# One transformer block on one core: the last of 128 expert slots without its expert part

### What is the reference?

```python
xn = _layernorm(x)                                  # x: 1 x 2048 x 512
out = x + attention(xn) + ffn(xn)

# attention: 8 heads of 64; q and k become bits (+1/-1), v goes through a sigmoid
sim  = einsum('bhtk,bhjk->bhtj', qb, kb)
attn = softmax(where(causal, sim, -inf))
xo   = einsum('bhtj,bhjv->bhtv', attn, vb)          # then emb1 * xo + emb0 * (1 - xo)

# ffn: each of the 2048 tokens goes to 4 of 64 experts, and to all of the shared part
_, topk_idx = top_k(logits + router_bias, 4)
hw  = silu(flat @ Wg[e]) * (flat @ Wu[e]) * combine[:, e]     # 512 -> 128, for the chosen experts
out = sum_e hw @ Wd[e]                                        # 128 -> 512
for i in range(2):                                  # shared part, 512 -> 512 -> 512
    out = out + (silu(flat @ Sg[i]) * (flat @ Su[i])) @ Sd[i]
```

### What was edited?

With 2048 tokens of 4 experts each and 64 experts, at most (8192 + 64 * 127) // 128 = 127 slots hold a token. The constant `FULL` is that number. The expert side now runs over slots 0 to 126: the weight load, the gather, the splits, the transposes, both products, the copy and the store of slot 127 are gone, and `y_dram` has 127 blocks. The shared unit of slot 127 stays. All of it lies in the unrolled steps and behind them; the loop is the same. The waits behind the loop count to `FULL`.

```diff
+FULL = (K * N + E * (P - 1)) // P
...
-        y_dram = nc.dram_tensor("y_dram", [SLOTS * P, D], F32, kind="Internal").ap()
+        y_dram = nc.dram_tensor("y_dram", [FULL * P, D], F32, kind="Internal").ap()
...
 # sync queue
-                if not isinstance(s, int) or s + 4 < SLOTS:
+                if not isinstance(s, int) or s + 4 < FULL:
                     sp.wait_ge(edn_low, s + 1)
                     load_expert(s + 4, f % 4)
...
                 if isinstance(s, int) and s == SLOTS - 1:
-                    sp.wait_ge(edn_low, SLOTS)
-                    sp.wait_ge(eup_low, SLOTS)
+                    sp.wait_ge(edn_low, FULL)
+                    sp.wait_ge(eup_low, FULL)
...
-            sp.wait_ge(y_ok, SLOTS)
-            sp.dma_start(y_slots[SLOTS - 1], ysb[:, (SLOTS - 1) % 2, :]).then_inc(y_out[(SLOTS - 1) % 2], 16)
...
 # ScalarE
+                expert = not isinstance(s, int) or s < FULL
-                more = not isinstance(s, int) or s + 1 < SLOTS
+                more = not isinstance(s, int) or s + 1 < FULL
                 if more:
                     expert_high(s + 1, f + 1, UP, eup_exp, gu_ps[0])
-                silu(0, s)
+                if expert:
+                    silu(0, s)
...
                 silu(1, s)
-                hidden_high(0, s)
+                if expert:
+                    hidden_high(0, s)
...
             act.activation(td[:, 0:1], td[:, 9:10], ACT.Exp)
             hidden_high(1, SLOTS - 1)
-            rows_out(SLOTS - 1, SLOTS - 1)
...
 # TensorE
-                pe.wait_ge(x_low, s + 1)
-                pe.wait_ge(eup_low, s + 1)
-                up(0, s, xT_r[:, f % 2], ew_r[f % 2])
+                expert = not isinstance(s, int) or s < FULL
+                if expert:
+                    pe.wait_ge(x_low, s + 1)
+                    pe.wait_ge(eup_low, s + 1)
+                    up(0, s, xT_r[:, f % 2], ew_r[f % 2])
...
-                if not isinstance(s, int) or s + 1 < SLOTS:
+                if not isinstance(s, int) or s + 1 < FULL:
                     transpose_tokens(s + 1, f + 1)
...
-                transpose_hidden(0, s)
+                if expert:
+                    transpose_hidden(0, s)
...
-            down_expert(SLOTS - 1, SLOTS - 1)
             transpose_hidden(1, SLOTS - 1)
             down_shared(SLOTS - 1, SLOTS - 1, NT - 1)
```

More of the change, by code:

```diff
@@ L459, in _ @@
             sp.wait_ge(part_out, 16 * NT)
-            sp.wait_ge(y_out[0], 16 * SLOTS // 2)
-            sp.wait_ge(y_out[1], 16 * SLOTS // 2)
+            sp.wait_ge(y_out[0], 16 * ((FULL + 1) // 2))
+            sp.wait_ge(y_out[1], 16 * (FULL // 2))
             sp.wait_ge(sh_ps, SLOTS)
@@ L532, in step @@
                 s = base + f
-                if f and (not isinstance(s, int) or s + 3 < SLOTS):
+                if f and (not isinstance(s, int) or s + 3 < FULL):
                     pool.wait_ge(gt_ps, s)
@@ L538, in _ @@
             slot_steps(step, lambda n: own.loop(n, NS, 1))
-            pool.wait_ge(edn_low, SLOTS)
-            pool.wait_ge(eup_low, SLOTS)
+            pool.wait_ge(edn_low, FULL)
+            pool.wait_ge(eup_low, FULL)
             for hh in range(2):
@@ L545, in _ @@
                 pool.wait_ge(other_half, hh + 1)
-            pool.wait_ge(y_out[0], 16 * SLOTS // 2)
-            pool.wait_ge(y_out[1], 16 * SLOTS // 2)
+            pool.wait_ge(y_out[0], 16 * ((FULL + 1) // 2))
+            pool.wait_ge(y_out[1], 16 * (FULL // 2))
             def rows_of(n):
@@ L760, in step @@
                 silu(1, s)
-                hidden_high(0, s)
-                if f == NS - 1 and more:
+                if expert:
+                    hidden_high(0, s)
+                if f == NS - 1 and (not isinstance(s, int) or s + 1 < SLOTS):
                     tile_high(i + 1)
@@ L767, in _ @@
             hidden_high(1, SLOTS - 1)
-            rows_out(SLOTS - 1, SLOTS - 1)
[L771 to L775, removed]
+            act.wait_ge(edn_low, FULL)
+            act.wait_ge(eup_low, FULL)
+            act.wait_ge(gt_ps, FULL)
+            act.wait_ge(y_ps, FULL)
+            act.wait_ge(gu_ps[0], FULL)
             act.wait_ge(gu_ps[1], SLOTS)
-            act.wait_ge(x_low, SLOTS)
+            act.wait_ge(x_low, FULL)
             def values_high(m, hh):
@@ L808, in part @@
                         if m == 0:
-                            act.wait_ge(y_out[0], 16 * SLOTS // 2)
-                            act.wait_ge(y_out[1], 16 * SLOTS // 2)
+                            act.wait_ge(y_out[0], 16 * ((FULL + 1) // 2))
+                            act.wait_ge(y_out[1], 16 * (FULL // 2))
                             act.wait_ge(part_out, 16 * NT)
@@ L1017, in step @@
                     down_shared(s - 1, f - 1, i)
-                transpose_hidden(0, s)
+                if expert:
+                    transpose_hidden(0, s)
             slot_steps(step, lambda n: pe.Fori(1, 1 + n))
-            down_expert(SLOTS - 1, SLOTS - 1)
             transpose_hidden(1, SLOTS - 1)
             down_shared(SLOTS - 1, SLOTS - 1, NT - 1)
-            pe.wait_ge(x_low, SLOTS)
-            pe.wait_ge(h_ok[0], SLOTS)
+            pe.wait_ge(x_low, FULL)
+            pe.wait_ge(h_ok[0], FULL)
             pe.wait_ge(h_ok[1], SLOTS)
-            pe.wait_ge(hT_low[0], SLOTS)
+            pe.wait_ge(hT_low[0], FULL)
             pe.wait_ge(hT_low[1], SLOTS)
-            pe.wait_ge(y_ok, SLOTS)
+            pe.wait_ge(y_ok, FULL)
             pe.wait_ge(sh_read, NT)
@@ L1354, in step @@
                 s = base + f
-                more = not isinstance(s, int) or s + 1 < SLOTS
+                expert = not isinstance(s, int) or s < FULL
+                more = not isinstance(s, int) or s + 1 < FULL
                 if more:
                     expert_low(s + 1, f + 1, UP, eup_exp, eup_low)
-                hidden(0, s, f)
+                if expert:
+                    hidden(0, s, f)
                 if f:
@@ L1365, in step @@
                 hidden(1, s, f)
-                hidden_low(0, s)
+                if expert:
+                    hidden_low(0, s)
                 if f == NS:
```

### What does the profiler show before the change?

One profiled execution on the slowest core, in us unless ns is written; L12 is line 12 of the kernel. 1 busy time (PEld: TensorE's weight loads), 2 busy tenths in 40 slices (PEclk: granted clock), 3 DMA queues, 4 the chain that ended last, 5 costly groups with the idle time before them and its releaser, 6 DMA issues.

```text
span 1155.4 us, 23388 instructions
## 1 busy us (share of the span) xinstructions
PE 1100.5 (95%) x7090; PEld 896.3 (78%) x7090; DVE 927.0 (80%) x1872; ACT 883.7 (76%) x1574; POOL 334.1 (29%) x348
## 2 busy tenths in 40 slices
PE   7999888689999999999999999999998999999998
PEld 5787666579999999999999999999974555555555
DVE  7569999578878878887888788878866777887877
ACT  5674766677777777777777777777769999999997
POOL 3000001233333333333333333332305888710000
PEclk9999999899999999999999999999999999999999
DMA  7831114697888888878888988898859999921401
GB/s 293 280 122 38 37 37 128 232 378 271 290 303 299 269 309 295 292 271 313 298 290 279 307 297 280 293 300 305 273 190 234 158 156 146 146 55 46 138 1 37
DMA packets 97408, 250.92 MB, mean 217 GB/s; under 512 B 11600, under 2 KB 32208, under 8 KB 96976
## 3 DMA queue, kind: packets, MB, share of 16 engines
q1 hardware_dynamic: 77904, 195.77, 49.8%
q0 software_dynamic: 19456, 54.54, 19.2%
HBM read 190.96 MB, written 59.31 MB: 217 GB/s over the span
## 4 chain that ended last, share of the span: by engine, by line
PE 73%; DVE 12%; ACT 7%; DMA 3%; issue 3%; SPq 1%; ACTq 0%; DVEq 0%
PE psum L835 59%; PE psum L963 5%; PE psum L1048 4%; ACT ph L803 3%; PE psum L976 2%; ACT pf L801 2%; DVE reg_c L1152 2%; DVE mraw L1133 2%; DMA sraw<-wshared 2%; DVE mix_r L1142 1%; DMA k_dram<-bits 1%; DVE reg_b L1255 1%; PE psum L874 1%; DVE reg_b L1254 1%; DMA reg_b<-x 1%
## 5 line engine op out<-in xcount | busy, mean ns | idle before, releaser
L1297 DVE TENSOR_TENSOR ew_r<-eraw,ew_r 128x1024 fp32r<-128x1024 f32 (+1 forms) x256 | 245.1, 958 | 80.1 <-ACT ew_r L696 69.2
L835 PE MATMUL psum<-ew_r,xT_r 128*128 128x256 f32 x1536 | 215.9, 290 | 8.2 <-issue 8.2
L517 POOL COPY idx_now<-table 128x1 uint32 (+1 forms) x128 | 73.6, 575 | 502.9 <-DVE chosen L1318 336.5
L835 PE MATMUL psum<-ph,v_r 128*65 128x512 f32 (+3 forms) x640 | 217.7, 389 | 0.5
L696 ACT ACTIVATE ew_r<-eraw 128x1024 fp32r<-128x1024 f32 (+1 forms) x256 | 215.7, 843 | 2.8 <-issue 2.8
L1411 DVE TENSOR_TENSOR pl<-pf,ph 128x1024 fp32r<-128x1024 f32 (+1 forms) x160 | 176.3, 1118 | 51.3 <-ACT ph L803 48.4
L835 PE MATMUL psum<-sw_r,xst_r 128*128 128x256 f32 x1536 | 216.6, 291 | 0.6
L835 PEld LDWEIGHTS psum<-ew_r,xT_r 128*128 128x128 f32 x1536 | 192.2, 191 | 20.0 <-issue 8.4
L835 PEld LDWEIGHTS psum<-sw_r,xst_r 128*128 128x128 f32 x1536 | 193.2, 192 | 2.0 <-DVE sw_r L1302 2.0
L801 ACT ACTIVATE pf<-psum 128x1024 f32<-128x1024 f32 (+1 forms) x160 | 154.3, 979 | 13.4 <-PE psum L1048 12.7
L725 ACT ACTIVATE h_r<-psum 128x128 fp32r<-128x128 f32 x256 | 71.1, 278 | 121.3 <-PE psum L976 121.3
(11 more groups left out here) (166 smaller groups left out, 1618.3 us busy)
## 6 DMA issues: line engine op xcount, KB each, us to landing
eraw<-wexperts SPq DMA_DIRECT2D x128, 768.0 KB, 7.0
y_dram<-ysb SPq DMA_DIRECT2D x128, 256.0 KB, 5.4
sraw<-wshared SPq DMA_DIRECT2D x8, 768.0 KB, 8.2
v_dram<-vals SPq DMA_DIRECT2D x4, 1040.0 KB, 5.2
vraw<-v_dram SPq DMA_DIRECT2D x8, 520.0 KB, 7.7
reg_b<-x SPq DMA_DIRECT2D x4, 1024.0 KB, 9.2
xn_dram<-reg_b SPq DMA_DIRECT2D x4, 1024.0 KB, 4.8
xT_dram<-xnT SPq DMA_DIRECT2D x16, 256.0 KB, 4.3
```

The lines of the kernel that those rows point to most:

```text
L517: own.step(pool.tensor_copy(idx_now[:, r:r + 1], table[:, bass.ds(s, 1)]))
L835: mm = pe.matmul(dst, lhs[a], rhs[b], start=first and n == 0, stop=last and n == 2)
L1297: dve.tensor_tensor(ew_r[f % 2][:, 1, cols], eraw[:, f % 4, cols], as_f32(ew_r[f % 2][:, 0, cols]), ALU.subtract).then_inc(done, 1)
```

### What were the times without the change?

| what | value |
|---|---|
| median of three runs | 1156.36 us (1153.14 to 1156.81) |
| the profiled execution's own time | 1157.14 us |
| its span in the trace | 1155.4 us |
| mean granted TensorE clock | 0.985 |
| busy, share of the span | PE 95%, PEld 78%, DVE 80%, ACT 76%, POOL 29% |
| chain that ended last, by engine | PE 73%, DVE 12%, ACT 7%, DMA 3%, issue 3% |

### What was expected?

TensorE was taken as the bound at the hand-over to attention; removed work less returning latency brought the last product, and likewise the keys' load, 1.45 us forward, so the end about 1.5 us: 1154.9 us, range 1151.8 to 1157.5.

### Faster or slower?

The edit hardly moved the run time (-0.28%).

The changed kernel took 1153.72 us, the median of 20 runs (1150.84 to 1159.52), against 1157.71 us for the kernel before (20 runs, 1153.06 to 1161.08): a ratio of 0.9972 with an interval of 0.9959 to 0.9985, or 3.2 us less (1.7 to 4.7). A second series of 12 runs gave 0.9993 (0.9978 to 1.0008), or 0.8 us less (2.5 less to 0.9 more). The profiled execution took 1155.37 us with a span of 1153.6 us and a mean granted clock of 0.980.

A forecast was written before the change was run, and what follows sets the result against it.

The forecast's parts named there:

- missing 768 KB load and gather: Weights and rows of the removed expert part: the prediction gave the 768 KB load slack, so only TensorE's work counts.
- The step on TensorE's work: Hand-over from slot loop to attention: less TensorE work, minus returning latency, starts the last product 1.45 us earlier, near 862.2.
- The first terms: Last two slots: transposes (0.35 us), up matmuls (1.52 us) and a down product leave; 1.0 us transpose-to-matmul latency returns, 0.74 idle.
- The first half of slot 127's shared unit: Slot 127, behind slot 126's down product: this half should finish about 1.0 us earlier.
- ScalarE's table load: Ahead of the last hidden copy: the 1.28 us load, which filled a pause before, now delays that copy.
- The loads for attention: Behind slot 125's store: the keys, first of the group, go out about 855.4 instead of 856.86, 1.45 us earlier.
- the scores wait for the values: Start of attention: the first scores wait for the first values as well, whose load group goes out 1.45 us earlier.
- attention itself is untouched: Behind the hand-over: attention stays as it was, so the end moves by about 1.5 us.
- a slower outcome: Attention's first 100 us: extra waits lower the clock from 0.98 by 0.06, costing 6 us, giving 1161 us; slower had chance 0.05.

### Why the prediction came true in its sum, and where its terms were off

The main cause of the gain is that TensorE has less to do in the last two slots: the last product of the slot stage starts 10.31 us behind slot 126's up product instead of 12.12, 1.81 us earlier, in both traces of the changed kernel alike. A kernel without three expert parts bears this out: each further slot without its expert part took TensorE 2.46 us instead of 4.92, and the kernel was 4.7 us faster (3.0 to 6.5). Leaving out only the transfers of three slots, with all work on the engines kept, gave a ratio of 1.000 (0.9985 to 1.0014) and first scores 14.29 us behind slot 126's up product, as in the kernel before (14.30), so the missing 768 KB load and gather are not the cause. With the rows' store at its old size the ratio was still 0.998 (0.9966 to 0.9994).

- The prediction was 1154.9 us, about 1.5 us less than before, most likely within 0.3%. The measured ratio was 0.9972 (0.9959 to 0.9985), 3.2 us less, and in a second series 0.9993 (0.9978 to 1.0008), 0.8 us less: about twice and half of what was foretold. In the traces 1.4 us are left of the gain where attention's first weighted sum starts. That this meets the foretold 1.5 us is partly luck: TensorE's last product gained 0.36 us more than foretold, and 0.42 us that were not foretold were lost to the clock. What lies behind that point took 283.7 to 284.9 us in the eight profiled executions of the two kernels and their variants, in no order that goes with the change; it goes with the granted clock of the first 8 us there, 0.85 in the shortest and 0.66 and 0.67 in the two longest.
- The step on TensorE's work had the right mechanism and a size that was too small: the last product was to start 1.45 us earlier and started 1.81 us earlier. The first terms fitted: slot 126's down product moved from 6.44 to 5.47 us behind its up product, 0.97 us, where 1.0 us was foretold, and the 0.74 us pause ahead of it came as foretold. The miss lies behind it: counted on the clock of the kernel before, the last product was foretold for 862.2 us and came at 861.85 (10.31 behind 851.54). The first half of slot 127's shared unit was not the reason: its up product came 0.90 us earlier (6.26 us behind slot 126's up product instead of 7.16), where about 1.0 us was foretold. From there to the last product, through ScalarE's table load, it took 4.05 us instead of 4.96, where the foretold places leave 4.5 (862.2 less 857.7, that up product's 858.70 in the kernel before less the 1.0): the prediction named only the load's 1.28 us in this stretch and set the whole some 0.45 us too long.
- ScalarE's table load did come onto the path. It took 1.28 us, and the copy ran only at 860.67 us, although its transpose had begun at 859.63. With the load moved behind the copy, the last product and the scores both came 0.66 us earlier. The Trainium skill (ScalarE: Activation LUTs, section "What ACT_TABLE_LOAD costs") gives about 1283 ns for the load and about 1380 ns of drain for each switch to a different set. The trace agrees on the load; a drain shows at this load in none of the eight executions: the Exp starts 1.29 or 1.30 us behind the start of the load (859.26 to 860.56 here), and the load 0.01 to 0.02 us behind the end of ScalarE's instruction ahead of it. The measurement decides.
- The loads for attention moved as foretold: the keys went out 3.84 us behind slot 126's up product instead of 5.32, 1.48 us earlier, where 1.45 us was foretold. That this was needed showed when the changed kernel's loads were held to their old place: the last product kept its place at 10.32 us, but the scores waited for the values and started at 14.31 us, where the kernel before had them at 14.30. Its times (ratio 0.9983, 0.9966 to 1.0) are too wide to show that loss. The prediction's reading that the scores wait for the values did not hold: the profile puts the 1.64 us wait ahead of the scores' first weights down to the values, but with the table load moved and the loads left in place the scores came 0.66 us earlier behind the same 1.64 us. Where no late load held them, the scores' weights followed the last product by 2.17 or 2.18 us, in the kernel before as well. There the values had little time to spare: issued 6.27 us behind slot 126's up product and, as in the kernel with held loads, landed some 7.9 us later, they were there about 0.14 us ahead of the scores (an estimate).
- The step "attention itself is untouched" missed. In the changed kernel the first four score matmuls took 1.86 us together instead of 1.02, because the granted clock had already fallen to 0.50, and 0.42 us of the 1.82 us that the scores had gained were given back by the first weighted sum. The prediction had a slower outcome in which longer waits lower the clock of attention. A lower clock did come but cost little: the stretch from 866 to 966 us ran at 0.97 instead of 0.98, not at the 0.92 that would have cost 6 us. That the longer waits brought it is not shown: without three expert parts the pauses ahead of the last product and of the scores were the same 1.35 and 1.24 us, and the four matmuls took 1.02 us.
- What stays open is the last microsecond or two of the measured size. Two timings of one kernel gave 3.2 and 0.8 us, and the traces account for 1.4 up to the first weighted sum; from slot 126's up product to the end they show 302.6 and 302.8 us with the change, against 303.9 us before it and 305.0 us with only the transfers of three slots left out. Whole times tell little at this size: the kernel with held loads had lost the whole gain in its trace (first weighted sum at 20.63 us against 20.21), and its median was still 2.24 us below that of the kernel before. Slot 126 started anywhere between 847.1 and 852.7 us in the eight profiled executions, with the earliest and the latest among variants of the changed kernel; that spread lies ahead of the change and is larger than the gain. No run isolated an effect of the change on those stages, and none was shown.

### What carries over to other kernels?

Work that is left out at the end of a pipelined loop is worth less than a slot of the loop: here 2.46 us of TensorE's time for each of the two slots ahead of the last, but 1.8 us for the last one, since the matmuls that went had covered the other engines' hand-over. Look for what else was hidden behind the removed work, here a table load and the first loads of the next stage: the loads moved along with it and kept the gain; the table load came to stand in front of the last copy and cost 0.66 us. When a gain is smaller than the spread of the stages ahead of it, count from an instruction just ahead of the change and enlarge the change, rather than compare whole times.

### What did the runs show of the hardware?

TensorE's clock fell at different points of the same code. Windows of the changed kernel (us; busy us and instructions of the five engines; PEclk, the granted clock; DMA share, GB/s), behind pauses of 0.74 us, 1.35 us ahead of the last product and 1.24 us ahead of the scores at 863.50:

```profile
859.00:863.50 4.50, 1.92 (x7) 0.84 (x6) 1.75 (x4) 1.90 (x4) 0.00 (x0) 0.90 0.99 298
863.50:868.00 4.50, 2.90 (x6) 0.53 (x6) 1.70 (x3) 3.45 (x4) 0.00 (x0) 0.50 0.41 146
868.00:872.50 4.50, 3.17 (x8) 1.51 (x8) 4.06 (x5) 4.13 (x5) 0.29 (x1) 0.50 0.93 340
```

The kernel before, with pauses of 0.74, 0.69 and 1.24 us up to the scores at 865.87 and 1.60 and 2.18 us behind them, fell later:

```profile
866.00:871.00 5.00, 1.49 (x6) 0.30 (x4) 2.46 (x3) 4.51 (x5) 0.00 (x0) 0.98 0.37 141
871.00:875.00 4.00, 3.73 (x11) 1.86 (x12) 3.71 (x4) 3.07 (x4) 0.00 (x0) 0.60 0.90 302
```

The length of these pauses does not settle it. Without three expert parts the pauses are 0.74, 1.35 and 1.24 us as in the changed kernel, with two more shared units in between, and the clock fell only behind the first scores (at 855.62):

```profile
855.62:861.62 6.00, 2.22 (x9) 0.72 (x9) 3.21 (x4) 5.37 (x6) 0.00 (x0) 0.86 0.54 169
```

No run isolated what sets the point. What the lower clock costs depends on what TensorE waits for. The earlier fall covered a stretch in which it mostly waits for ScalarE: in the kernel before it was busy for 1.49 of 5.00 us there, and ScalarE for 4.51. So 4.5 us at 0.50 (863.5 to 868) cost 0.42 us. All four traces with the clock at 0.50 from the first score on took 6.32 or 6.33 us from the scores' weights to the first weighted sum, the other four 5.90 or 5.91. Behind the first weighted sum TensorE has no pause for some microseconds, and there the time goes with the clock, though no run set the clock alone: the eight traces range from a clock of 0.85 to 0.66 in the first 8 us, and from 283.7 to 284.9 us up to the end, in nearly the same order. 0.50 is the lower of the two levels, 1.2 GHz of 2.4.

The first loads of attention are slow enough to reach onto the path: in the kernel with its loads held, the first values (520 KB, issued at 859.08, behind 512 KB of keys and 256 KB of queries) released the scores 7.9 us later, at 866.97.
